# Attention output projection with stationary weights and 512 moving tokens, and the result turned back by TensorE

## Chip, cores and metric

One NeuronCore of a Trainium2 chip runs the whole kernel as one program. The metric is device time in microseconds (us), the median of several executions. Lower is better.

## The reference

A layer in three steps over x (16 sequences of 64 tokens, 256 channels): cross attention over a context of 1601 rows, a gated delta rule block with a SwiGLU part, and a quantised feed-forward part. Each adds to x. Only the last line of the cross attention is touched by the change: the context vectors of 16 heads are mapped to 128 channels each (w_kc_kv) and then to the 256 channels of x (Wo).

```python
def _L0_xattn_ref(hidden_q, kv_c, Wq, w_kc_q, w_kc_kv, W_qr, W_kr, Wo):
    ...
    ctx_c = jnp.einsum('bhsl,bld->bhsd', attn, kv_rope)
    ctx_lat = jnp.einsum('bhsd,hkd->bshk', ctx_c, w_kc_kv)
    out = ctx_lat.reshape(b, s, H * K) @ Wo.T
    return out
...
x = x + _L0_xattn_ref(_layernorm(x, axis=-1), ctx_512, ...)
x = x + _L0_attn_ref(_layernorm(x, axis=-1), ...)
x = x + _L0_ffn_ref(_layernorm(x, axis=-1), ...)
```

B = 16, H = 16 heads, 64 context channels per head, 1024 tokens in all.

## The kernel before

The phases run one after the other, each in a block of its own that ends with a barrier of all engines: load, norm (n1), fold, attention, attention out, norm (n2), gates, delta, norm (n3), SwiGLU (up and down), quantised feed-forward. `resid` holds the 1024 tokens as NT = 8 tiles of P = 128 tokens with D = 256 channels.

`fold_phase` multiplies w_kc_kv and Wo of each head beforehand into one map from 64 context channels to 256 output channels. The map is kept in two float32r parts: `out_hi`, written twice, on partitions 0 to 63 and on 64 to 127 (L396), and the rest `out_lo` on 64 partitions (L398). `attention_phase` leaves the context vectors of all heads in `q_split` [P, tile, head, token]: the high part on partitions 0 to 63, the rest on 64 to 127 (L741 and L808, its last instructions).

`attention_out_phase` (L844 to L867) is the stage that the change rewrites. For each tile of 128 tokens it sums over 16 heads into one PSUM tile `o_sum` [128 tokens, 256 channels]. Each head takes two matmuls: L858 has the head's 128 tokens as weights on all 128 rows and `out_hi` as the moving operand with 256 columns; L859 has the same tokens on 64 rows only and `out_lo` moving. That makes 8 x 16 x 2 = 256 matmuls of 256 columns, each with a weight load of its own. VectorE adds each finished tile to `resid` (L866). Two `o_sum` tiles alternate, so that the next tile is summed while one is added. In the trace, `128*64` stands for a weight load of 128 rows and 64 columns, and `128x256` for an operand of 128 partitions and 256 elements. L52 is the barrier at the end of a phase.

Other stages serve as measures in the prediction: the SwiGLU up projection (L1852, 144 float32r matmuls of 512 columns with 128x128 weights), the SwiGLU down projection (L1862, 256 columns, weights on 128 and sometimes on 64 rows), the attention's scores (L662 and L663, 512 columns in eight pieces of 64), the transposes of float32 tiles (L203, L623), and the fold's plain float32 matmuls (L323).

Of the kernel before, what the change touches and what calls it, by code (L numbers as in the profile page):

```python
# [7 lines left out]
F32 = mybir.dt.float32  # L8
F32R = mybir.dt.float32r
BF16 = mybir.dt.bfloat16  # L10
ALU = mybir.AluOpType
ACT = mybir.ActivationFunctionType
AX_X = mybir.AxisListType.X

P = 128
D = 256
DCH = D // P
B, T = 16, 64
TOK = B * T
NT = TOK // P  # L20

XH, XK, XC, XQ, XR = 16, 128, 64, 192, 64
# [38 lines left out]
def start_at_one(nc, semaphores):  # L61

    with nc.Block() as block:

        @block.sync
        def _(sp):
            for sem in semaphores:
                sp.sem_inc(sem, 1)


def past(count):

    return count + 1
# [136 lines left out]
def fold_phase(nc, w, ident, hi, lo, q_split, out_hi, out_lo):  # L210
# [7 lines left out]
    with ExitStack() as ctx:  # L218
        m = Pools(nc, ctx)
# [17 lines left out]
        turned, rope_copied, kcq_copied, wo_copied = (m.sem("f_" + s) for s in ("turned", "rope_copied", "kcq_copied", "wo_copied"))  # L237
        rope_map_done, rope_map_copied, lat_done, lat_copied = (m.sem("f_" + s) for s in ("rope_map_done", "rope_map_copied", "lat_done", "lat_copied"))
        map_done, map_hi_copied, map_copied = (m.sem("f_" + s) for s in ("map_done", "map_hi_copied", "map_copied"))
        out_done, out_hi_copied, out_copied = (m.sem("f_" + s) for s in ("out_done", "out_hi_copied", "out_copied"))  # L240
        q_done, q_hi_copied, q_copied = (m.sem("f_" + s) for s in ("q_done", "q_hi_copied", "q_copied"))
        start_at_one(nc, m.semaphores)
        block = ctx.enter_context(nc.Block())
        LOADS = 10

        def over_pairs(eng, prologue, maps, turn, queries):

            def step(i, more):
                for p in range(2):
                    n = i * 2 + p  # L250
                    maps(n, p)
                    if more or p == 0:
                        turn(n + 1, i + p, 1 - p)
                    queries(n, p)

            prologue()
            with eng.Fori(0, PAIRS // 2 - 1) as i:
                step(i, True)
            step(PAIRS // 2 - 1, False)

        @block.sync
        def _(sp):
# [23 lines left out]
        def _(pe):  # L286
# [55 lines left out]
            def queries(n):  # L342

                pe.wait_ge(map_copied, past(n + 1))
                for half in range(2):
# [5 lines left out]
                    last.then_inc(q_done, 1)  # L351

            over_pairs(pe, lambda: turn(0, 0, 0), maps, turn, lambda n, p: queries(n))

        @block.scalar
# [29 lines left out]
        @block.vector  # L385
        def _(dve):
            def turn(n, i, p):
                dve.wait_ge(turned, past(n * 3 + 3))
                dve.wait_ge(out_done, past(n))
                nc.vector.tensor_copy(woT[:].rearrange("p a b -> p (a b)"), ps_wo[:]).then_inc(wo_copied, 1)  # L390

            def maps(n, p):
                dve.wait_ge(out_done, past(n + 1))
                maps = ps_out[0:XC, :].rearrange("p (h d) -> p h d", h=2)
                for part in range(2):
                    nc.vector.tensor_copy(out_hi[part * XC:(part + 1) * XC, bass.ds(n * 2, 2), :], maps).then_inc(out_hi_copied, 1)  # L396
                dve.wait_ge(out_hi_copied, past(n * 2 + 2))
                nc.vector.tensor_tensor(out_lo[:, bass.ds(n * 2, 2), :], maps, out_hi[0:XC, bass.ds(n * 2, 2), :],  # L398
                                        ALU.subtract).then_inc(out_copied, 1)
                dve.wait_ge(map_hi_copied, past(n + 1))  # L400
                nc.vector.tensor_tensor(map_lo[:].rearrange("p a b -> p (a b)"), ps_map[:, 0:D],
                                        map_hi[:].rearrange("p a b -> p (a b)"), ALU.subtract).then_inc(map_copied, 1)

            def queries(n, p):
                for half in range(2):
                    for h in range(2):
                        dve.wait_ge(q_hi_copied, past(n * 4 + half * 2 + h + 1))
                        where = (slice(half * 4, (half + 1) * 4), bass.ds(n * 2 + h, 1))
                        q = q_split[0:XC, where[0], where[1], :].rearrange("p b h t -> p b (h t)")
                        rest = q_split[XC:P, where[0], where[1], :].rearrange("p b h t -> p b (h t)")  # L410
                        src = ps_q[h * XC:(h + 1) * XC, half, :].rearrange("p (b t) -> p b t", t=2 * T)
                        last = nc.vector.tensor_tensor(rest, src, q, ALU.subtract)
                    last.then_inc(q_copied, 1)

            over_pairs(dve, lambda: turn(0, 0, 0), maps, turn, queries)
            dve.wait_ge(q_copied, past(PAIRS * 2))

# [423 lines left out]
            over_batches(dve, main, prep0, fin_last)  # L841


def attention_out_phase(nc, ctx_split, out_hi, out_lo, resid):  # L844

    with ExitStack() as ctx:
        m = Pools(nc, ctx)
        sums = [m.ps(f"o_sum{i}", [P, D]) for i in range(2)]
        done, added = m.sem("o_done"), m.sem("o_added")
        block = ctx.enter_context(nc.Block())  # L850

        @block.tensor
        def _(pe):
            for n in range(NT):
                if n >= 2:
                    pe.wait_ge(added, n - 1)
                for h in range(XH):
                    nc.tensor.matmul(sums[n % 2][:], ctx_split[:, n, h, :], out_hi[:, h, :], start=(h == 0), stop=False)  # L858
                    last = nc.tensor.matmul(sums[n % 2][:], ctx_split[0:XC, n, h, :], out_lo[:, h, :], start=False, stop=(h == XH - 1))  # L859
                last.then_inc(done, 1)  # L860

        @block.vector
        def _(dve):
            for n in range(NT):
                dve.wait_ge(done, n + 1)
                nc.vector.tensor_tensor(resid[:, n, :], resid[:, n, :], sums[n % 2][:], ALU.add).then_inc(added, 1)  # L866
            dve.wait_ge(added, NT)  # L867

# [1304 lines left out]
def perceiver_layer_kernel(nc, *args):  # L2175
    ins = dict(zip(_INS + ["cos", "sin"], args))
    out = args[-1]
    cross = {k[len("L0_xattn_"):]: v for k, v in ins.items() if k.startswith("L0_xattn_")}
    delta = {k[len("L0_attn_"):]: v for k, v in ins.items() if k.startswith("L0_attn_")}
    with ExitStack() as ctx:  # L2180
        m = Pools(nc, ctx)
        resid, ident = m.sb("resid", [P, NT, D]), m.sb("ident", [P, P])
        load_phase(nc, ins["x"], resid, ident)

        with ExitStack() as cross_ctx:
            mc = Pools(nc, cross_ctx)
            q_split = mc.sb("q_split", [P, NT, XH, P], F32R)
            out_hi, out_lo = mc.sb("out_hi", [P, XH, D], F32R), mc.sb("out_lo", [XC, XH, D], F32R)
            with ExitStack() as fold_ctx:
                mf = Pools(nc, fold_ctx)  # L2190
                hi, lo = mf.sb("x_hi", [P, DCH, TOK], F32R), mf.sb("x_lo", [P, DCH, TOK], F32R)
                norm_phase(nc, "n1_", resid, ident, hi, lo)
                fold_phase(nc, cross, ident, hi, lo, q_split, out_hi, out_lo)
            attention_phase(nc, ins["ctx_512"], ins["cos"], ins["sin"], ident, q_split)
            attention_out_phase(nc, q_split, out_hi, out_lo, resid)

        with ExitStack() as delta_ctx:
            md = Pools(nc, delta_ctx)
            total = md.sb("total", [P, NT, D])
            hi, lo = md.sb("h_hi", [P, DCH, TOK], F32R), md.sb("h_lo", [P, DCH, TOK], F32R)  # L2200
            g_tok, beta_tok = md.sb("g_tok", [P, NT, GH]), md.sb("beta_tok", [P, NT, GH])
            norm_phase(nc, "n2_", resid, ident, hi, lo, second=1e-5, channel_weight=delta["rms1_w"], rows=total)
            gates_phase(nc, hi, lo, delta["Wa"], delta["Wb"], delta["dt_bias"], delta["A_log"], g_tok, beta_tok)
            delta_phase(nc, delta, ident, hi, lo, g_tok, beta_tok, total)
            norm_phase(nc, "n3_", total, ident, hi, lo, centre=False, channel_weight=delta["rms2_w"])
            swiglu_phase(nc, delta, hi, lo, total, resid)
        quantised_phase(nc, ins["L0_ffn_w1"], ins["L0_ffn_b1"], ins["L0_ffn_w2"], ins["L0_ffn_b2"], ident, resid, out)
# [32 lines left out]
```

## Time and profile before

| | |
|---|---|
| median of 3 runs | 2785.61 us (2781.79 to 2786.69) |
| span of the profiled execution | 2783.3 us |
| PE busy | 2275.0 us (82%) |
| DVE busy | 1320.1 us (47%) |
| ACT busy | 879.4 us (32%) |
| POOL busy | 713.0 us (26%) |
| attention out stage, first matmul to the end of the last add | 1226.38 to 1357.45 us |

The span runs from the first to the last instruction of one profiled execution. PE is TensorE's matmuls, PEld its weight loads, DVE is VectorE, ACT is ScalarE, POOL is GpSimd. A busy PE is not PE at its peak: matmuls are pipelined, and the duration of one includes its way through the array, so the distance from one start to the next tells the rate. The granted clock is a share of 2.4 GHz: 0.50 is 1.2 GHz, 1.00 is 2.4 GHz.

### The profile page before, as it was taken

The page shows a single profiled execution, that of the slowest core. Times are in us where ns is not written, and L with a number is a line of the kernel's source. Part 1 is how long each engine was busy: PE and PEld are TensorE (multiplying, and loading weights), DVE is VectorE, ACT ScalarE, POOL GpSimd, SP SyncE. Part 2 cuts the span into 40 slices and gives each one's busy share as a digit, 9 for nine tenths or more (in the row PEclk, how much of TensorE's full clock was granted, in tenths as well). Part 3 has the DMA queues.
Part 4 walks back from the last instruction along what each step waited for, and adds up shares of the span by engine and source line. Part 5 has one row for each costly group of instructions (what it writes and reads, how often), then busy time and mean ns, then how long its engine had stood idle before and what let it go on. Part 6 is the DMA issues. An engine that isn't in the chain of part 4 may idle for free. (4 is left out here: it accounts for less than half of the span.)

```text
span 2783.3 us, 48329 instructions
## 1 busy us (share of the span) xinstructions
PE 2275.0 (82%) x18595; PEld 1668.8 (60%) x18596; DVE 1320.1 (47%) x1947; ACT 879.4 (32%) x1096; POOL 713.0 (26%) x890
## 2 busy tenths in 40 slices
PE   4859999999999999999637888888888888887564
PEld 3535555555555555565426777777777777777552
DVE  3336544444444444430233555555555555554457
ACT  2223222222222222220132444444444444443325
POOL 0024323233323233210033333333323333322000
PEclk7568656656565655565566888888888888888676
DMA  1120000000000000000001111111111111110010
GB/s 55 53 50 11 11 11 16 11 11 11 10 11 11 11 11 5 4 1 0 2 17 24 24 23 23 23 23 23 23 23 23 23 23 23 23 18 13 32 40 16
DMA packets 210473, 52.96 MB, mean 19 GB/s; under 512 B 184060, under 2 KB 207420, under 8 KB 210364
## 3 DMA queue, kind: packets, MB, share of 16 engines
q1 hardware_dynamic: 210364, 51.33, 8.8%
q8 instruction: 90, 1.47, 0.2%
q14 instruction: 19, 0.16, 0.0%
HBM read 39.75 MB, written 7.34 MB: 17 GB/s over the span
## 5 line engine op out<-in xcount | busy, mean ns | idle before, releaser
L798 DVE TENSOR_REDUCE a_chunk_max<-a_ps_r 128x1 f32<-128x402 f32 x512 | 285.8, 574 | 375.4 <-PE a_ps_r L632 374.5
L766 ACT ACTIVATE a_probs<-a_ps_s 128x1024 f32<-128x1024 f32 (+1 forms) x208 | 212.9, 1023 | 717.9 <-PE a_ps_s L663 717.9
L1598 DVE SCALAR_TENSOR_TENSOR d_conv<-d_pj,d_taps,d_conv 128x496 f32<-128x496 f32 (+5 forms) x384 | 279.4, 732 | 267.1 <-ACT d_conv L1461 258.1
L588 POOL TENSOR_TENSOR a_probs_lo<-a_probs 128x1024 bf16<-128x1024 f32 x96 | 181.7, 1892 | 679.4 <-ACT a_probs L766 671.5
L632 PE MATMUL a_ps_r<-a_k_hi,a_q_max 64*128 64x402 f32 x512 | 310.2, 636 | 28.8 <-DVE q_split L808 20.5
L662 PE MATMUL a_ps_s<-q_split,a_k_hi 128*128 (+2 forms) x416 | 277.4, 667 | 1.3 <-DVE a_q_max L805 1.3
L632 PEld LDWEIGHTS a_ps_r<-a_k_hi,a_q_max 64*128 64x128 f32 x512 | 132.3, 272 | 211.8 <-DVE a_chunk_max L798 164.2
L663 PE MATMUL a_ps_s<-a_q_max,a_k_lo 72*128 72x512 f32 (+1 forms) x416 | 225.5, 542 | 0.7 <-issue 0.7
L1461 ACT ACTIVATE d_conv<-d_pj,d_taps 128x512 f32<-128x512 f32 (+1 forms) x128 | 87.1, 680 | 308.3 <-PE d_pj L1251 308.2
L678 PE MATMUL a_ps_acc<-a_v_hi,a_probs 128*128 128x65 bf16 (+1 forms) x1664 | 178.0, 224 | 0.1
L679 PE MATMUL a_ps_acc<-a_v_lo,a_probs 128*128 128x64 bf16 (+1 forms) x1664 | 177.9, 224 | 0.0
L662 PEld LDWEIGHTS a_ps_s<-q_split,a_k_hi 128*128 128x128 f32 (+1 forms) x416 | 104.1, 250 | 103.1 <-issue 98.2
L827 DVE TENSOR_TENSOR a_probs_lo<-a_probs 128x1024 bf16<-128x1024 f32 (+1 forms) x112 | 136.8, 1221 | 45.9 <-ACT a_probs L766 45.9
L678 PEld LDWEIGHTS a_ps_acc<-a_v_hi,a_probs 128*128 128x128 bf16 (+1 forms) x1664 | 157.0, 120 | 0.5 <-issue 0.5
L679 PEld LDWEIGHTS a_ps_acc<-a_v_lo,a_probs 128*128 128x128 bf16 (+1 forms) x1664 | 156.0, 119 | 0.2
L1179 POOL TENSOR_TENSOR d_decay_m<-d_decay,d_mult 128x1024 f32<-128x1024 f32 x16 | 30.4, 1900 | 418.9 <-DVE d_mult L1616 418.9
L688 PEld LDWEIGHTS a_ps_acc<-a_v_hi,a_probs_lo 128*128 128x128 bf16 (+1 forms) x1664 | 84.7, 117 | 62.1 <-issue 59.4
L663 PEld LDWEIGHTS a_ps_s<-a_q_max,a_k_lo 72*128 72x128 f32 (+1 forms) x416 | 115.0, 277 | 6.9 <-issue 4.3
L1294 PE MATMUL d_r<-ident,d_vs 96*128 96x96 f32 x256 | 39.3, 317 | 93.6 <-DVE d_vn L1639 70.1
L688 PE MATMUL a_ps_acc<-a_v_hi,a_probs_lo 128*128 128x65 bf16 (+1 forms) x1664 | 113.7, 225 | 0.6 <-DVE a_probs_lo L827 0.6
L1260 PE MATMUL d_r<-d_head_sel,d_sq 128*128 128x2 f32 x256 | 72.7, 353 | 32.6 <-ACT d_yb L1488 25.0
L1294 PEld LDWEIGHTS d_r<-ident,d_vs 96*128 96x128 f32 x256 | 31.7, 184 | 100.6 <-DVE d_vn L1639 73.2
(358 smaller groups left out, 4839.0 us busy)
## 6 DMA issues: line engine op xcount, KB each, us to landing
a_kv<-in_ctx_dram SPq DMA_DIRECT2D x16, 384.0 KB
a_q_max<-q_split SPq DMA_DIRECT2D x16, 256.0 KB, 3.3
inv_back<-d_inv_both SPq DMA_DIRECT2D x16, 256.0 KB, 2.0
d_x_both<-inv_back SPq DMA_DIRECT2D x128, 32.0 KB, 2.4
d_raw_v<-in_L_attn_Wv_dram SPq DMA_DIRECT2D x16, 192.0 KB, 2.5
d_raw_g<-in_L_attn_Wg_dram SPq DMA_DIRECT2D x16, 192.0 KB, 2.5
d_raw_o<-in_L_attn_Wo_dram SPq DMA_DIRECT2D x16, 192.0 KB, 2.5
f_wq<-in_L_xattn_Wq_dram SPq DMA_DIRECT2D x8, 256.0 KB
```

The costliest lines, as they stand in the source:

```text
L588: nc.gpsimd.tensor_tensor(probs_lo[0:w, k % 3, :], probs[0:w, (k + p) % 2, :], upper[0:w, (k + p) % 2, :], ALU.subtract).then_inc(s["lo_po ...
L632: last = nc.tensor.matmul(bank[:, 0:MC], q_max[0:XC, p, rows * P:(rows + 1) * P], k_hi[0:XC, p, c * MC:(c + 1) * MC], start=True, stop=True)
L662: nc.tensor.matmul(out, k_hi[:, p, k * P:k * P + w], q, start=True, stop=False)
L663: last = nc.tensor.matmul(out, k_lo[:, p, k * P:k * P + w], q_max[:, p, half * 512:(half + 1) * 512], start=False, stop=True)
L678: nc.tensor.matmul(out, weights, v_hi[0:w, p, k, :], start=(k == 0 and j % 4 == 0), stop=False, skip_group_check=True)
L679: nc.tensor.matmul(out[:, 0:XC], weights, v_lo[0:w, p, k, :], start=False, stop=False, skip_group_check=True)
L688: last = nc.tensor.matmul(acc[:, j // 4, j % 4], probs_lo[0:w, k % 3, j * P:(j + 1) * P], v_hi[0:w, p, k, :], start=False, stop=(k == KT - ...
L766: nc.scalar.activation(probs[0:width(k), (k + p) % 2, :], ps_s[(k + p) % 2][0:width(k), :], ACT.Exp).then_inc(s["exp_done"], 1)
L798: nc.vector.tensor_reduce(chunk_max[:, j // 4, j % 4:j % 4 + 1], bank[:, 0:MC], AX_X, ALU.max).then_inc(s["r_used"], 1)
L827: nc.vector.tensor_tensor(probs_lo[0:w, k % 3, :], probs[0:w, (k + p) % 2, :], upper[0:w, (k + p) % 2, :], ALU.subtract).then_inc(s["lo_dv ...
L1461: nc.scalar.activation(conv[t % 2][0:rows, toks], PJ[0:rows, toks], ACT.Copy, scale=taps[0:rows, t, TAPS - 1:TAPS]).then_inc(s["tap3"], 1)
L1598: ins = nc.vector.scalar_tensor_tensor(out=dst, in0=src[:, :, 0:T - d], scalar=taps[0:rows, t, TAPS - 1 - d:TAPS - d], in1=dst, op0=ALU.mu ...
```

## The change

The two operands change places. The weights are now 128 of the 256 output channels of a head's map, and 512 tokens (four tiles, in four pieces of 128) move. One sum covers 128 channels and 512 tokens, one PSUM bank, and there are four of them: 2 halves of the tokens x 2 halves of the channels, each 16 heads x 2 matmuls, 128 matmuls of 512 columns in all. `out_lo` grows to 128 partitions; GpSimd clears the new ones at the start of the fold phase, so both matmuls of a head now have all 128 rows. ScalarE copies each sum to SBUF (`by_channel`), TensorE turns it back in blocks of 128x128 (16 transposes in all, eight per half of the tokens) into `back`, and VectorE adds two tiles at a time to `resid`. The order on TensorE is project, project, project, turn the first half, project, turn the second half.

```diff
--- before.py
+++ after.py
@@ -239,6 +239,7 @@
         map_done, map_hi_copied, map_copied = (m.sem("f_" + s) for s in ("map_done", "map_hi_copied", "map_copied"))
         out_done, out_hi_copied, out_copied = (m.sem("f_" + s) for s in ("out_done", "out_hi_copied", "out_copied"))
         q_done, q_hi_copied, q_copied = (m.sem("f_" + s) for s in ("q_done", "q_hi_copied", "q_copied"))
+        rest_cleared = m.sem("f_rest_cleared")
         start_at_one(nc, m.semaphores)
         block = ctx.enter_context(nc.Block())
         LOADS = 10
@@ -257,6 +258,11 @@
             with eng.Fori(0, PAIRS // 2 - 1) as i:
                 step(i, True)
             step(PAIRS // 2 - 1, False)
+
+        @block.gpsimd
+        def _(pool):
+            nc.gpsimd.memset(out_lo[XC:P].bitcast(F32), 0.0).then_inc(rest_cleared, 1)
+            pool.wait_ge(rest_cleared, past(1))
 
         @block.sync
         def _(sp):
@@ -395,7 +401,7 @@
                 for part in range(2):
                     nc.vector.tensor_copy(out_hi[part * XC:(part + 1) * XC, bass.ds(n * 2, 2), :], maps).then_inc(out_hi_copied, 1)
                 dve.wait_ge(out_hi_copied, past(n * 2 + 2))
-                nc.vector.tensor_tensor(out_lo[:, bass.ds(n * 2, 2), :], maps, out_hi[0:XC, bass.ds(n * 2, 2), :],
+                nc.vector.tensor_tensor(out_lo[0:XC, bass.ds(n * 2, 2), :], maps, out_hi[0:XC, bass.ds(n * 2, 2), :],
                                         ALU.subtract).then_inc(out_copied, 1)
                 dve.wait_ge(map_hi_copied, past(n + 1))
                 nc.vector.tensor_tensor(map_lo[:].rearrange("p a b -> p (a b)"), ps_map[:, 0:D],
@@ -841,30 +847,59 @@
             over_batches(dve, main, prep0, fin_last)
 
 
-def attention_out_phase(nc, ctx_split, out_hi, out_lo, resid):
+def attention_out_phase(nc, ident, ctx_split, out_hi, out_lo, resid):
 
     with ExitStack() as ctx:
         m = Pools(nc, ctx)
-        sums = [m.ps(f"o_sum{i}", [P, D]) for i in range(2)]
-        done, added = m.sem("o_done"), m.sem("o_added")
+        half_tiles = NT // 2
+        sums = m.ps("o_sums", [P, DCH, TOK])
+        by_channel = m.sb("o_by_channel", [P, DCH, TOK])
+        back = m.ps("o_back", [P, NT, D])
+        summed, copied, turned, added = m.sem("o_summed"), m.sem("o_copied"), m.sem("o_turned"), m.sem("o_added")
         block = ctx.enter_context(nc.Block())
+
+        def tokens(half):
+            return slice(half * 512, half * 512 + 512)
 
         @block.tensor
         def _(pe):
-            for n in range(NT):
-                if n >= 2:
-                    pe.wait_ge(added, n - 1)
+            def project(half, c):
+                out = sums[:, c, tokens(half)]
+                tiles = slice(half * half_tiles, (half + 1) * half_tiles)
                 for h in range(XH):
-                    nc.tensor.matmul(sums[n % 2][:], ctx_split[:, n, h, :], out_hi[:, h, :], start=(h == 0), stop=False)
-                    last = nc.tensor.matmul(sums[n % 2][:], ctx_split[0:XC, n, h, :], out_lo[:, h, :], start=False, stop=(h == XH - 1))
-                last.then_inc(done, 1)
+                    moving = ctx_split[:, tiles, h, :]
+                    nc.tensor.matmul(out, out_hi[:, h, c * P:(c + 1) * P], moving, start=(h == 0), stop=False)
+                    last = nc.tensor.matmul(out, out_lo[:, h, c * P:(c + 1) * P], moving, start=False, stop=(h == XH - 1))
+                last.then_inc(summed, 1)
+
+            def turn(half):
+                pe.wait_ge(copied, half * DCH + DCH)
+                for n in range(half * half_tiles, (half + 1) * half_tiles):
+                    for c in range(DCH):
+                        last = nc.tensor.transpose(back[:, n, c * P:(c + 1) * P], by_channel[:, c, n * P:(n + 1) * P], ident[:])
+                    if n % 2 == 1:
+                        last.then_inc(turned, 1)
+
+            project(0, 0)
+            project(0, 1)
+            project(1, 0)
+            turn(0)
+            project(1, 1)
+            turn(1)
+
+        @block.scalar
+        def _(act):
+            for half in range(2):
+                for c in range(DCH):
+                    act.wait_ge(summed, half * DCH + c + 1)
+                    nc.scalar.activation(by_channel[:, c, tokens(half)], sums[:, c, tokens(half)], ACT.Copy).then_inc(copied, 1)
 
         @block.vector
         def _(dve):
-            for n in range(NT):
-                dve.wait_ge(done, n + 1)
-                nc.vector.tensor_tensor(resid[:, n, :], resid[:, n, :], sums[n % 2][:], ALU.add).then_inc(added, 1)
-            dve.wait_ge(added, NT)
+            for k in range(NT // 2):
+                dve.wait_ge(turned, k + 1)
+                nc.vector.tensor_tensor(resid[:, 2 * k:2 * k + 2, :], resid[:, 2 * k:2 * k + 2, :], back[:, 2 * k:2 * k + 2, :], ALU.add).then_inc(added, 1)
+            dve.wait_ge(added, NT // 2)
 
 
 
@@ -2185,14 +2220,14 @@
         with ExitStack() as cross_ctx:
             mc = Pools(nc, cross_ctx)
             q_split = mc.sb("q_split", [P, NT, XH, P], F32R)
-            out_hi, out_lo = mc.sb("out_hi", [P, XH, D], F32R), mc.sb("out_lo", [XC, XH, D], F32R)
+            out_hi, out_lo = mc.sb("out_hi", [P, XH, D], F32R), mc.sb("out_lo", [P, XH, D], F32R)
             with ExitStack() as fold_ctx:
                 mf = Pools(nc, fold_ctx)
                 hi, lo = mf.sb("x_hi", [P, DCH, TOK], F32R), mf.sb("x_lo", [P, DCH, TOK], F32R)
                 norm_phase(nc, "n1_", resid, ident, hi, lo)
                 fold_phase(nc, cross, ident, hi, lo, q_split, out_hi, out_lo)
             attention_phase(nc, ins["ctx_512"], ins["cos"], ins["sin"], ident, q_split)
-            attention_out_phase(nc, q_split, out_hi, out_lo, resid)
+            attention_out_phase(nc, ident, q_split, out_hi, out_lo, resid)
 
         with ExitStack() as delta_ctx:
             md = Pools(nc, delta_ctx)
```

## Rows read from the trace of the kernel before

**Rows 1.** The page, its first line

```profile
span 2783.3 us, 48329 instructions
```

**Rows 2.** Stretches: busy us and count per engine, then granted clock, DMA

```profile
1226.00:1357.50 131.50, 130.60 (x256) 73.22 (x256) 3.37 (x8) 0.00 (x0) 0.00 (x0) 0.50 0.00 0
2625.50:2630.90 5.40, 5.33 (x13) 4.17 (x14) 0.01 (x1) 0.00 (x0) 0.00 (x0) 0.50 0.00 0
2631.00:2661.00 30.00, 30.00 (x133) 24.55 (x131) 16.56 (x23) 14.69 (x23) 0.00 (x0) 1.00 0.00 1
2665.20:2672.00 6.80, 6.80 (x29) 5.91 (x28) 0.42 (x1) 0.00 (x0) 0.00 (x0) 0.50 0.00 0
```

**Rows 3.** Timeline (start us, us) of the stage that the change rewrites

```profile
1226.38 0.55 PE L858 MATMUL o_sum<-out_hi,q_split 128*128 128x256 f32 x1 [2.52 <-PEq L52]
...
1356.40 0.29 PEld L859 LDWEIGHTS o_sum<-out_lo,q_split 64*128 64x128 f32 x1 [0.22 <-issue]
1356.41 0.58 PE L859 MATMUL o_sum<-out_lo,q_split 64*128 64x256 f32 x1
1357.03 0.42 DVE L866 TENSOR_TENSOR resid<-resid,o_sum 128x256 f32<-128x256 f32 x1 [15.90 <-PE o_sum L859]
```

**Rows 4.** Timeline of the SwiGLU down projection, from 128 to 64 rows

```profile
2665.97 0.41 PE L1862 MATMUL s_down<-s_w_lo,s_p_hi 128*128 128x256 f32 x1
2666.18 0.41 PE L1862 MATMUL s_down<-s_w_hi,s_p_lo 128*128 128x256 f32 x1
2666.53 0.58 PE L1862 MATMUL s_down<-s_w_hi,s_p_hi 64*128 64x256 f32 x1
2666.91 0.41 PE L1862 MATMUL s_down<-s_w_lo,s_p_hi 64*128 64x256 f32 x1
```

**Rows 5.** Timeline of the SwiGLU up projection, first and last of 144

```profile
2625.57 0.79 PE L1852 MATMUL s_up<-h_hi,s_w_hi 128*128 128x512 f32 x1 [13.21 <-DVE s_w_lo L1822]
...
2660.50 0.19 PEld L1852 LDWEIGHTS s_up<-h_hi,s_w_lo 128*128 128x128 f32 x1
2660.73 0.39 PE L1852 MATMUL s_up<-h_hi,s_w_lo 128*128 128x512 f32 x1
2661.15 0.60 ACT L1811 ACTIVATE s_gate<-s_up 128x512 f32<-128x512 f32 x1 [0.73 <-PE s_up L1852]
```

**Rows 6.** Timeline of the scores in attention, full clock

```profile
1215.80 0.40 PE L662 MATMUL a_ps_s<-q_split,a_k_hi 128*128 128x512 f32 x1
1216.03 0.39 PE L663 MATMUL a_ps_s<-a_q_max,a_k_lo 72*128 72x512 f32 x1
```

**Rows 7.** Timeline of float32 transposes and of a 128x512 read from PSUM

```profile
270.60 0.86 PEld L623 LDWEIGHTS a_ps_r<-ident,a_keys 128*128 128x128 f32 x8
271.30 0.60 ACT L739 ACTIVATE a_k_hi<-a_ps_r 128x512 fp32r<-128x512 f32 x1 [0.49 <-PE a_ps_r L623]
...
1221.19 0.69 DVE L832 TENSOR_TENSOR a_outs<-a_ps_acc,a_recip 128x512 f32<-128x512 f32 x1
...
1374.01 3.28 PEld L203 LDWEIGHTS n_turned<-ident,n_centred 128*128 128x128 f32 x16 [17.32 <-DVE n_centred L168]
1376.09 1.11 ACT L196 ACTIVATE h_hi<-n_turned,n_weight 128x1024 fp32r<-128x1024 f32 x1 [7.09 <-PE n_turned L203]
```

**Rows 8.** Stretch of the same eight transposes, columns as in Rows 2

```profile
270.00:271.00 1.00, 1.00 (x26) 0.96 (x23) 0.45 (x3) 0.81 (x1) 0.11 (x1) 1.00 0.00 0
```

**Rows 9.** Timeline of plain float32 matmuls in the fold phase, half clock

```profile
40.12 1.97 PE L323 MATMUL f_ps_out<-f_woT,f_kckv 128*64 128x256 f32 x4
42.02 1.97 PE L330 MATMUL f_ps_small<-f_rope_map,f_kcqT 96*128 96x64 f32 x8
```

**Rows 10.** A POOL memset by its line, and POOL after the fold

```profile
L1132 POOL MEMSET d_af<- x1: 951/951/951, 1411.3 to 1411.3; 128x1024 f32 x1
...
180.53 0.15 POOL L540 MEMSET a_kv<- 128x64 f32 x1 [178.97 <-POOLq L52]
```

## Prediction

> **What bounds the kernel now.** I read the page first, then the stage that the change touches, by stretches and by the timeline. The span is 2783.3 us [rows 1] against a median of 2785.61 us, a difference of 2.3 us that I take as unchanged; savings in the span are taken off the median. The phases follow each other behind barriers, so time saved in one phase comes off the end, unless a later phase is slowed. The attention out stage runs from the first matmul at 1226.38 to the end of the last add at 1357.03 + 0.42 = 1357.45: 131.07 us [rows 3]. In that stretch PE is busy for 130.60 of 131.50 us, VectorE for 3.37, ScalarE, POOL and DMA for nothing [rows 2]. So TensorE alone sets this stage. The reader is to see that "busy" hides two losses there.
>
> The first is the distance between matmuls. 256 of them start within 1356.41 - 1226.38 = 130.03 us, so 130.03 / 255 = 0.51 us each [rows 3]. A matmul of the same 256 columns at the same granted clock of 0.50 follows its neighbour after 0.21 us in the SwiGLU down projection, as long as both use 128 rows (2665.97 to 2666.18) [rows 4]. When the weights go from 128 to 64 rows the distance is 0.35 us to the first such matmul and 0.38 us to the next [rows 4]. The attention out stage changes the row count at every matmul: 128 in L858, 64 in L859. Its weight load takes 0.29 us and starts only 0.01 us before its own matmul [rows 3], and 0.29 + 0.21 = 0.50 is nearly the distance measured: load and stream lie one behind the other. In the SwiGLU up projection, where all loads have 128 rows, the load of 0.19 us starts at 2660.50, 0.23 us ahead of its matmul at 2660.73, beside the one before [rows 5].
>
> The second is the clock: 0.50 for the whole 131 us [rows 2], which is 1.2 GHz. The SwiGLU up projection also began at 0.50, for 5.4 us, and then held 1.00 for 30 us of dense streaming [rows 2].
>
> **The stream of the new stage.** It removes 256 matmuls of 256 columns and adds 128 of 512. The columns streamed stay the same (65,536); what goes is the change of rows, since `out_lo` now has 128 partitions. Turning the operands round saves no column by itself. The nearest rows for the new stream are the SwiGLU up projection's: float32r, 512 columns, 128x128 weights, a new load for each matmul. Its 144 matmuls start within 2660.73 - 2625.57 = 35.16 us, the slow beginning included [rows 5]. The new stage has 16 fewer; at 0.23 us between starts at full clock [rows 6] that is 3.7 us, so 31.5 us from first to last start. Bounds: at half clock a start takes twice the 0.21 us of 256 columns [rows 4], 0.42, so a start of the stage at full clock would save about 13 x (0.42 - 0.23) = 2.5 us (13 matmuls stand in the slow beginning [rows 2]); a slow beginning as long as the 6.8 us in the down projection [rows 2] adds 1.4 / 2 = 0.7 us. No row shows a moving operand in four pieces of 128, 8 KB apart. The nearest has eight pieces of 64 and starts every 0.23 us [rows 6], the far end is plain float32, priced under the rivals. I take 0.23, by the rows that also move float32r in pieces.
>
> A rule of the Trainium skill speaks against this price: "TensorE: Matmul & The Clock Gate", in the section on packing small matmuls, says that a weight load overlaps matmuls in flight only where its row group differs. By it all 128 loads would lie open, and the result would be that of rival three. The up projection's rows do not agree: same rows, and the load beside the matmul [rows 5]; the stage of today, with differing rows, has its loads in the open [rows 3].
>
> **The transposes and the end.** Turning the first half comes between two projections: eight loads at 0.86 / 8 = 0.11 us at full clock [rows 7], 0.9 us in all; at half clock 3.28 / 2 = 1.6 us [rows 7]. Its copies were made during the 32 matmuls of project(1, 0), 32 x 0.23 = 7.4 us against two copies of 0.60, so it waits for nothing. Three of the four ScalarE copies and the first half's adds lie beside TensorE; without that cover the copies would cost 3 x 0.60 = 1.8 us and the adds 2 x 0.69 = 1.4 us.
>
> What stands open is the end, counted from the last matmul's start: 0.42 us until ScalarE begins and 0.60 for its 128x512 copy [rows 5], 0.05 to TensorE (estimate, as between ScalarE and VectorE: the up projection's rows end 0.03 apart), then the transposes. ScalarE read four of them 0.70 us after the first load [rows 7]; two adds of 0.69 us follow one another (the price of a 128x512 read from PSUM with two inputs [rows 7]), and the second four are done by then (0.70 + 0.43 = 1.13 < 1.39). So 0.42 + 0.60 + 0.05 + 0.70 + 2 x 0.69 = 3.15 us. At half clock eight transposes take 2.08 us to the reader [rows 7]: 0.42 + 0.60 + 0.05 + 2.08 + 0.69 = 3.84.
>
> **The small parts.** The memset of `out_lo` covers 64 partitions x 4096 elements. At 0.951 us for 1024 elements [rows 10] that is 3.8 us, on a POOL that does nothing for 178.97 us until the fold phase ends [rows 10]. Hidden; without cover 3.8 us. Three more semaphores cost instructions of a few hundredths each: 0.1 us by estimate, between 0 and 0.3. TensorE's new wait before turn(0) has only transposes and project(1, 1) queued behind it, and is met long before; before turn(1) it is the 0.42 + 0.60 + 0.05 counted above. `by_channel` lives in a phase that holds little else, and nothing is moved past a DMA queue.
>
> **The sum.** 31.5 + 0.9 + 3.15 = 35.5 us, so the stage ends near 1262 instead of 1357.45. 131.07 - 35.5 - 0.1 = 95.5 us saved; 2785.61 - 95.5 = 2690 us. Of that about 76 us (256 x (0.51 - 0.21)) come from the rows alone, some 25 more from the clock, and the transposes and the longer end give 4 back.
>
> **Rivals.**
> One, the clock falls after turn(0). Here eight transposes stood in dense work and the granted clock of that stretch was 1.00 [rows 8], which speaks against it. If it falls, the last 32 matmuls cost 32 x (0.42 - 0.23) = 6.1 us more and the transposes 0.7 + 0.7: 2690 + 7.5 = 2698. The same page of the Trainium skill, in its section on transposes, holds that transposes do not bring the full clock about; here the stretch agrees only in so far as others worked around them. A longer slow beginning lands between the two. 12%.
>
> Two, the clock stays at 0.50 as in the stage of today, which was 99% busy and never rose [rows 2]. Then 127 x 0.42 + 1.6 + 3.84 = 58.8 us, 72.2 saved: 2713. Against it: the up projection has the same matmuls and did rise. 6%.
>
> Three, the loads stay in the open, that is, the change doesn't do what it needs to. Then each matmul costs 0.19 + 0.23 = 0.42: 127 x 0.42 + 0.9 + 3.15 = 57.4, 73.6 saved: 2712. 3%.
>
> Four, slower: the moving operand in pieces far apart streams at the rate of plain float32. Place: all 128 matmuls. Price: the fold's L323, plain float32, takes 42.02 - 40.12 = 1.90 us for two products of 256 columns at half clock [rows 9], so 1.90 us for 512. Then 127 x 1.90 + 1.6 + 3.84 = 247 us, 116 lost: 2901. It decides from (131.07 - 4.1) / 127 = 1.00 us per matmul. Against it: the scores move pieces of 64 at 0.23 us [rows 6]. 2%.
>
> **How the numbers follow.** The forecast has 76%, its rivals 12, 6, 3 and 2, and 1% is left for a gain eaten by a lower clock in the later phases, near 2785. The likeliest is 2690. Its own range: 2.5 less and 1.5 more on the stage, and some 4 us on both sides for the spread of the three runs (4.9 us) and for how the next phases fall against the clock. That is 2683 to 2696; with rival one, 2683 to 2703 holds about 83%. A measurement of this kernel tells about 0.2%, 5.6 us, from no change. Faster by more than that: 97%; within: 1%; slower: 2%.
>
> **What would show it.** In the profile after, matmuls of the stage should start 0.42 us apart for some 5 us and then 0.23 us apart, with loads starting one matmul ahead; the granted clock of the stage should be 1.00 for most of it; 16 transposes at 0.11 us; the last add should end near 1262. Starts 0.42 or more apart at clock 1.00 would mean rival three, 0.42 to the end at 0.50 rival two, and 1 us or more rival four. The prediction is wrong if the stage takes over 45 us or if the phases after it differ by more than 5 us.

## The result and the profile after

The changed kernel takes 2698.22 us in the median of four runs (2692.09 to 2700.41), the kernel before 2786.15 us (four runs beside it): a ratio of 0.9676, 95% interval 0.9657 to 0.9696 (the two medians alone give 0.9684). The forecast was 2690 us with a range of 2683 to 2703. The profiled execution has this span, to be held against [rows 1]:

```profile
span 2696.7 us, 48109 instructions
```

That is 86.6 us less than before. The stage itself lost more than that. The next fence is the timeline of the stage (start us, us, then engine, line and operation): its first matmuls, the turn of the first half, and its end. It answers to [rows 3].

```profile
1235.30 0.77 PE L871 MATMUL o_sums<-q_split,out_hi 128*128 128x512 f32 x1 [2.67 <-PEq L52]
1235.86 0.63 PE L872 MATMUL o_sums<-q_split,out_lo 128*128 128x512 f32 x1
1236.29 0.63 PE L871 MATMUL o_sums<-q_split,out_hi 128*128 128x512 f32 x1
...
1259.22 0.39 PE L871 MATMUL o_sums<-q_split,out_hi 128*128 128x512 f32 x1
1259.22 0.19 PEld L872 LDWEIGHTS o_sums<-q_split,out_lo 128*128 128x128 f32 x1
1259.44 0.39 PE L872 MATMUL o_sums<-q_split,out_lo 128*128 128x512 f32 x1
1259.45 1.02 PEld L879 LDWEIGHTS o_back<-ident,o_by_channel 128*128 128x128 f32 x8
1259.68 1.03 PE L879 MATMUL o_back<-ident,o_by_channel 128*128 128x128 f32 x8
1259.87 0.60 ACT L895 ACTIVATE o_by_channel<-o_sums 128x512 f32<-128x512 f32 x1 [6.66 <-PE o_sums L872]
1260.31 1.29 DVE L901 TENSOR_TENSOR resid<-resid,o_back 128x512 f32<-128x512 f32 x2 [26.11 <-PE o_back L879]
1260.44 0.19 PEld L871 LDWEIGHTS o_sums<-q_split,out_hi 128*128 128x128 f32 x1
1260.47 0.48 PE L871 MATMUL o_sums<-q_split,out_hi 128*128 128x512 f32 x1
...
1267.61 0.39 PE L872 MATMUL o_sums<-q_split,out_lo 128*128 128x512 f32 x1
1268.03 0.60 ACT L895 ACTIVATE o_by_channel<-o_sums 128x512 f32<-128x512 f32 x1 [7.56 <-PE o_sums L872]
1268.68 0.85 PEld L879 LDWEIGHTS o_back<-ident,o_by_channel 128*128 128x128 f32 x8 [1.11 <-ACT o_by_channel L895]
1268.68 1.09 PE L879 MATMUL o_back<-ident,o_by_channel 128*128 128x128 f32 x8 [0.69 <-ACT o_by_channel L895]
1269.37 1.28 DVE L901 TENSOR_TENSOR resid<-resid,o_back 128x512 f32<-128x512 f32 x2 [7.78 <-PE o_back L879]
```

The stage runs from 1235.30 to 1269.37 + 1.28 = 1270.65: 35.35 us instead of 131.07. The reader is to see three things. The second and third matmul start 0.43 us apart (1235.86 to 1236.29), and those before the first turn 0.22 us (1259.22 to 1259.44). The loads start one matmul ahead: the load at 1259.22 starts with one matmul and belongs to the next, at 1259.44. And the end takes 3.04 us from the last matmul's start at 1267.61. The clock stands in the stretches of the stage (busy us and count of PE, PEld, DVE, ACT and POOL, then the granted clock, DMA share and GB/s), which answer to [rows 2]:

```profile
1235.20:1240.60 5.40, 5.30 (x13) 4.19 (x14) 0.00 (x0) 0.00 (x0) 0.00 (x0) 0.50 0.00 0
1241.00:1259.00 18.00, 18.00 (x81) 14.86 (x81) 0.00 (x0) 1.20 (x2) 0.00 (x0) 1.00 0.00 1
1259.00:1261.00 2.00, 2.00 (x14) 1.76 (x13) 0.69 (x2) 0.60 (x1) 0.00 (x0) 1.00 0.00 0
1261.00:1270.80 9.80, 8.08 (x39) 6.30 (x37) 1.88 (x3) 0.60 (x1) 0.00 (x0) 1.00 0.00 0
```

It is 0.50 for the first 5.4 us, as at the start of the SwiGLU up projection, then 1.00 to the end, through both turns (1259 to 1261 and 1268.7 to 1269.5) as well. The clearing of `out_lo` ran at the start of the fold phase beside the first loads and took 3.51 us (forecast 3.8):

```profile
27.32 3.51 POOL L264 MEMSET out_lo<- 64x4096 f32 x1 [25.77 <-POOLq L63]
```

What doesn't fit is the time before the stage: it began at 1235.30 instead of 1226.38 [rows 3], 8.92 us late. After the stage both kernels need the same: 2783.3 - 1357.45 = 1425.85 us before, 2696.7 - 1270.65 = 1426.05 us after. So 95.7 us were won in the stage and 8.9 us lost ahead of it. 5.2 us of these came up at the end of the fold phase (the attention phase's first load of `a_kv` is issued at 189.35 instead of 184.16), the other 3.7 in the attention phase. Stretches at the end of the fold phase, before and then after, columns as above:

```profile
165.00:170.00 5.00, 4.63 (x28) 3.33 (x28) 2.71 (x4) 1.84 (x4) 0.00 (x0) 1.00 0.01 3
170.00:175.00 5.00, 2.55 (x14) 1.80 (x13) 1.99 (x5) 1.57 (x3) 0.00 (x0) 1.00 0.00 0
175.00:180.00 5.00, 1.86 (x6) 1.05 (x6) 1.91 (x3) 1.18 (x2) 0.00 (x0) 0.69 0.00 0
```

```profile
165.00:170.00 5.00, 5.00 (x19) 2.99 (x18) 1.71 (x3) 1.56 (x3) 0.00 (x0) 0.55 0.02 3
170.00:175.00 5.00, 3.70 (x17) 3.33 (x17) 2.14 (x4) 0.66 (x2) 0.00 (x0) 0.50 0.00 0
175.00:180.00 5.00, 2.89 (x7) 1.78 (x8) 1.38 (x2) 1.19 (x2) 0.00 (x0) 0.50 0.00 0
```

From 165 to 175 us the granted clock was 1.00 in one execution and 0.50 to 0.55 in the other. Whether the change does that, or chance, is the second question of the experiments.

### The profile page after: what moved, and what is told of

It is laid out like the page before. It is cut to its first block and busy times, and to the rows that moved or that the text cites. A ratio compares the mean times of both kernels' runs of the same rounds, so it can differ in the third digit from the quotient of the medians.

```text
span 2696.7 us, 48109 instructions
## 1 busy us (share of the span) xinstructions
PE 2182.0 (81%) x18484; PEld 1625.0 (60%) x18484; DVE 1321.3 (49%) x1943; ACT 882.5 (33%) x1100; POOL 716.8 (27%) x891
## 5 line engine op out<-in xcount | busy, mean ns | idle before, releaser
L1295 PE MATMUL d_r<-d_head_sel,d_sq 128*128 128x2 f32 x256 | 72.7, 354 | 32.6 <-ACT d_yb L1523 25.0
```

## The experiments

**What made the stage shorter?** Theory rows: the alternation of 128 and 64 rows kept every load in the open, that is, the load didn't run beside the matmul ahead of it, and the stream sparse; padding `out_lo` ends it. Theory shape: 512 moving columns per load hide the load, which 256 don't. Three kernels tell these apart.

*e1: only the rows.* The operands as before, `out_lo` on 128 partitions, cleared as in the change:

```diff
-   last = nc.tensor.matmul(sums[n % 2][:], ctx_split[0:XC, n, h, :], out_lo[:, h, :], ...)
+   last = nc.tensor.matmul(sums[n % 2][:], ctx_split[:, n, h, :], out_lo[:, h, :], ...)
```

> The operands stay as before (tokens as weights, 256 columns moving, no transposes); only out_lo has 128 partitions, cleared by GpSimd, and L859's matmul has 128 rows. Theory rows (the change of row count at every matmul keeps the loads in the open, and the sparse stream keeps the clock down): the stage streams the same 65,536 columns at 0.12 us per 256 once the clock is up, 31.5 us from first to last start as in the changed kernel, plus 1.04 us to the end of the last add: 32.6 us instead of 131, total about 98 us under before. Theory shape (512 columns per load are what hides the loads): 256 columns don't cover a load of 0.19 to 0.29 us, the stage stays at 100 us or more and the total within 30 us of before.

Measured: 2690.56 us (2688.95 to 2698.14), 0.9661 of before (0.964 to 0.9682). Its stage goes from 1231.79 to 1265.54, 33.75 us. Timeline and stretches:

```profile
1231.79 0.55 PE L864 MATMUL o_sum<-out_hi,q_split 128*128 128x256 f32 x1 [2.51 <-PEq L52]
...
1261.92 0.28 PE L865 MATMUL o_sum<-out_lo,q_split 128*128 128x256 f32 x1
1261.92 0.19 PEld L864 LDWEIGHTS o_sum<-out_hi,q_split 128*128 128x128 f32 x1
1262.04 0.28 PE L864 MATMUL o_sum<-out_hi,q_split 128*128 128x256 f32 x1
...
1264.80 0.28 PE L865 MATMUL o_sum<-out_lo,q_split 128*128 128x256 f32 x1
1265.12 0.42 DVE L872 TENSOR_TENSOR resid<-resid,o_sum 128x256 f32<-128x256 f32 x1 [3.42 <-PE o_sum L865]
```

```profile
1231.80:1237.00 5.20, 5.20 (x24) 5.20 (x25) 0.00 (x0) 0.00 (x0) 0.00 (x0) 0.50 0.01 3
1237.20:1264.80 27.60, 27.60 (x233) 27.60 (x231) 2.95 (x7) 0.00 (x0) 0.00 (x0) 1.00 0.00 1
```

A matmul of 256 columns starts every 0.12 us and its load of 0.19 us starts with the matmul ahead of it: 256 columns do hide the load. The clock rises as in the changed kernel, after 5.2 us. Theory shape falls. Turning the operands is not what brought the gain; the stage without it is 1.6 us shorter. Two numbers of the expectation were off: the stage takes 33.75 us instead of 32.6, because first and last start lie 33.01 us apart (1231.79 to 1264.80) and not 31.5, and the median lies 94.4 us under that of before (2784.92 us in these runs), not 98.

*e2: turned, but with 64 rows again.* The changed kernel, the second matmul of each head on 64 rows:

```diff
+   moving_hi = ctx_split[0:XC, tiles, h, :]
-   last = nc.tensor.matmul(out, out_lo[:, h, c * P:(c + 1) * P], moving, ...)
+   last = nc.tensor.matmul(out, out_lo[0:XC, h, c * P:(c + 1) * P], moving_hi, ...)
```

> The changed kernel, but the second matmul of each head reads only 64 rows of out_lo and of the tokens, so that the row count changes at every matmul again, with 512 columns moving. Theory rows: each load lies open again, 0.19 + 0.23 = 0.42 us a matmul at full clock or 0.29 + 0.43 = 0.72 at half clock: the stage takes 57 us or 97 us instead of 35.4, the total 22 or 61 us over the changed kernel. Theory shape: 512 columns hide the load whatever the rows, the stage takes 35 to 37 us.

Measured: 2751.66 us (2748.95 to 2759.95), 0.9878 of before (0.9856 to 0.99). The stage takes 97.62 us (1230.15 to 1327.77), the half-clock case of theory rows. Timeline and stretches:

```profile
1250.38 0.29 PEld L872 LDWEIGHTS o_sums<-q_split,out_hi 128*128 128x128 f32 x1 [0.44 <-issue]
1250.38 0.79 PE L872 MATMUL o_sums<-q_split,out_hi 128*128 128x512 f32 x1
1251.10 0.28 PEld L873 LDWEIGHTS o_sums<-q_split,out_lo 64*128 64x128 f32 x1 [0.44 <-issue]
1251.10 0.79 PE L873 MATMUL o_sums<-q_split,out_lo 64*128 64x512 f32 x1
```

```profile
1230.00:1240.00 10.00, 9.85 (x14) 4.01 (x14) 0.00 (x0) 0.00 (x0) 0.00 (x0) 0.50 0.00 0
1240.00:1300.00 60.00, 60.00 (x85) 23.92 (x85) 0.00 (x0) 1.52 (x3) 0.00 (x0) 0.50 0.00 0
1300.00:1328.00 28.00, 26.35 (x48) 11.90 (x46) 2.75 (x4) 0.87 (x2) 0.00 (x0) 0.50 0.00 0
```

Each load of 0.29 us starts with its own matmul, and the matmuls stand 0.72 us apart, 0.29 + 0.43. With 512 columns the loads lie as open as in [rows 3], and the clock doesn't rise in the stage. Its median lies 33.3 us under that of before, as much as the stage is shorter (131.07 - 97.62 = 33.45). The expectation had 61 us over the changed kernel; against its first median, from other runs, it is 53.4.

*e3: 64 rows kept, but grouped.* The kernel before, the 16 matmuls on 128 rows of a tile first, then its 16 on 64 rows:

```diff
                 for h in range(XH):
                     nc.tensor.matmul(sums[n % 2][:], ctx_split[:, n, h, :], out_hi[:, h, :], ...)
+                for h in range(XH):
                     last = nc.tensor.matmul(sums[n % 2][:], ctx_split[0:XC, n, h, :], out_lo[:, h, :], ...)
```

> The kernel before, out_lo still on 64 rows, but the 16 matmuls of 128 rows of a tile come first and its 16 of 64 rows after them: 16 changes of the row count in the stage instead of 255. Theory rows: about 31.5 us of stream plus 16 changes of 0.1 to 0.3 us, 33 to 37 us with the end; total about 95 us under before. Theory shape: no gain, 131 us. If 64-row loads were slow in themselves and not their alternation, half the stage would stay slow: about 80 us.

Measured: 2694.9 us (2693.37 to 2696.52), 0.9668 of before (0.9651 to 0.9686); the stage takes 39.27 us (1233.61 to 1272.88). Groups of 16 on TensorE:

```profile
1233.61 3.75 PE L858 MATMUL o_sum<-out_hi,q_split 128*128 128x256 f32 x16 [2.52 <-PEq L52]
1237.29 3.78 PE L860 MATMUL o_sum<-out_lo,q_split 64*128 64x256 f32 x16
1241.00 3.78 PE L858 MATMUL o_sum<-out_hi,q_split 128*128 128x256 f32 x16
1244.71 2.55 PE L860 MATMUL o_sum<-out_lo,q_split 64*128 64x256 f32 x16
1247.19 2.17 PE L858 MATMUL o_sum<-out_hi,q_split 128*128 128x256 f32 x16
1249.29 2.17 PE L860 MATMUL o_sum<-out_lo,q_split 64*128 64x256 f32 x16
1251.38 2.17 PE L858 MATMUL o_sum<-out_hi,q_split 128*128 128x256 f32 x16
```

Groups on 64 rows take as long as groups on 128 (3.71 us each from 1237.29 on at half clock; 2.10 and 2.09 us from 1247.19 on at full clock), so 64 rows are not slow in themselves; only the change costs. At half clock a group of 16 takes 3.71 us, against 16 x 0.2133 = 3.41 by the spacing within a group (0.21 in [rows 4]): 0.30 us a change. At full clock it is 2.10 - 16 x 0.12 = 0.18 us. Both are about one load, 0.29 and 0.19 us: each change leaves one load in the open. Fifteen changes make some 3 us. Another 3 us went into the beginning, which stayed at half clock for some 12 us here (the group at 1244.71 is the one in which it rises), instead of 5.3. With that the stage lies above the 33 to 37 us expected; the longer beginning was not foreseen, and why it is longer stays open. Only the order of the sum was changed in e3, no matmul was altered, nor a byte of memory added, and it has nearly the whole gain.

Not every change of rows costs this. The scores in attention alternate between 128 and 72 rows, and start 0.23 us apart [rows 6]. Their loads, in the kernel before:

```profile
1215.57 0.19 PEld L662 LDWEIGHTS a_ps_s<-q_split,a_k_hi 128*128 128x128 f32 x1
1215.80 0.19 PEld L663 LDWEIGHTS a_ps_s<-a_q_max,a_k_lo 72*128 72x128 f32 x1
```

The load of 72 rows at 1215.80 starts with the matmul of 128 rows and belongs to the one at 1216.03. What the runs show holds for 128 and 64 rows; why 72 rows behave otherwise no run shows.

**Why is the start of the stage 8.9 us late?** Theory memset: the clearing in the fold phase unsettles that phase every time. Theory spread: where the clock rises in the fold and attention phases differs from one execution to the next, whatever the kernel. The kernels: e4, the kernel before with the clearing alone; e5, the changed kernel again; e6, e1 again; e7, the changed kernel with the clearing in the load phase; e8, the kernel before again.

e4's edit is the clearing of the change in the kernel before, with `out_lo` on 128 partitions and `out_lo[0:XC]` in L859:

```diff
+        @block.gpsimd
+        def _(pool):
+            nc.gpsimd.memset(out_lo[XC:P].bitcast(F32), 0.0).then_inc(rest_cleared, 1)
+            pool.wait_ge(rest_cleared, past(1))
...
+   last = nc.tensor.matmul(sums[n % 2][:], ctx_split[0:XC, n, h, :], out_lo[0:XC, h, :], ...)
```

> The kernel before with only the change's memset and its semaphore in the fold phase and the wider out_lo; the attention out stage is that of before (131 us). In the changed kernel's profile the stage itself took 35.4 us as forecast, but began 8.9 us later (1235.30 instead of 1226.38): 5 us were lost at the end of the fold phase and 4 in attention, both at a lower granted clock. Theory memset (the added instructions delay or unsettle the fold phase every time): the stage begins near 1235 here too and the total is 5 to 9 us over before. Theory spread (where the clock rises and falls in fold and attention differs from one execution to the next): no steady difference, the total within 0.2% of before, and the stage begins anywhere from 1224 to 1237.

Measured: 2790.58 us (2780.4 to 2795.93, 12 runs), before 2784.92 (2781.78 to 2808.72, 17 runs); ratio 1.0004 (0.9986 to 1.0023). Its stage began at 1237.42, 11 us late. By the start this looks like the memset. The totals don't decide: the medians lie 5.7 us apart, the means 1.8 us, and the interval of the ratio reaches from 3.9 us less to 6.4 us more. e5 and e6 are unaltered repeats; e7's edit, which also takes the clearing out of the fold phase:

```diff
 def load_phase(nc, x, resid, ident, out_lo):
...
             pool.wait_ge(ident_ready, 1)
+            nc.gpsimd.memset(out_lo[XC:P].bitcast(F32), 0.0).then_inc(rest_cleared, 1)
+            pool.wait_ge(rest_cleared, 1)
```

> The changed kernel once more, unaltered, to see how steady its total and the start of its stage are. Its first profile had the stage at 35.4 us but everything before it 8.9 us late. Theory spread: the median over these runs comes down towards 2690 to 2694, and the stage begins at another time than 1235. Theory memset (the clearing in the fold phase costs 5 to 9 us every time): the median stays at 2698 and the stage begins near 1235 again.

> The operands as before, out_lo on 128 rows, no transposes, in more rounds and beside the changed kernel on one chip. Its stage took 33.7 us, the changed kernel's 35.4. If only the stages differ, its total is 1.7 us under the changed kernel's, less than can be told; if turning the operands gained anything on the whole, it is over it.

> The changed kernel with the clearing of out_lo's upper rows moved from the fold phase to the load phase at the start, where GpSimd also waits for nothing; the fold phase is then that of before. Theory memset: the total is 5 to 9 us under the changed kernel's, near 2690, and the stage begins near 1226. Theory spread: within 5 us of the changed kernel on the same chip, with the stage beginning anywhere from 1226 to 1237.

> The kernel before once more, unaltered, for a second profile: when does its attention out stage begin? Theory spread: not at 1226.4 again but up to 10 us later or a little earlier. Theory memset: 1226 again, within 1 us.

Measured on one chip: e5 2699.1 us (2694.63 to 2706.22), e6 2697.24 (2694.26 to 2700.94), e7 2697.35 (2687.15 to 2701.34), before 2790.41 (2781.83 to 2795.15, 9 runs). Ratios: 0.9677 (0.9652 to 0.9703), 0.967 (0.9647 to 0.9692), 0.9659 (0.9632 to 0.9686). The kernel before in its second profile, first and last lines of its stage:

```profile
1237.07 0.55 PE L858 MATMUL o_sum<-out_hi,q_split 128*128 128x256 f32 x1 [2.52 <-PEq L52]
...
1367.71 0.42 DVE L866 TENSOR_TENSOR resid<-resid,o_sum 128x256 f32<-128x256 f32 x1 [15.90 <-PE o_sum L859]
```

The same program, not one instruction altered, began its stage at 1237.07 instead of 1226.38 and needed 2793.9 us instead of 2783.3. It issued the first load of `a_kv` at 187.85, 3.7 us late; the other 7.0 us came up in attention. Its stretches at the end of the fold phase:

```profile
165.00:170.00 5.00, 5.00 (x19) 3.08 (x17) 2.02 (x3) 1.56 (x3) 0.00 (x0) 0.50 0.00 0
170.00:175.00 5.00, 3.70 (x15) 3.31 (x15) 1.83 (x4) 0.66 (x2) 0.00 (x0) 0.50 0.01 3
175.00:180.00 5.00, 2.89 (x8) 1.75 (x7) 1.38 (x2) 1.18 (x2) 0.00 (x0) 0.75 0.00 0
```

They are like those of the changed kernel, not like those of its own first profile. From 165 to 175 us all nine later profiles stand at 0.50 to 0.55, with the clearing in the fold phase and without it (e3, e7, e8); the first profile alone stood at 1.00 there. All ten profiles, from the same two lines each and the span:

| | clearing in fold | stage begins | stage takes | from its end to the end |
|---|---|---|---|---|
| before | no | 1226.38 | 131.07 | 1425.85 |
| before again (e8) | no | 1237.07 | 131.06 | 1425.8 |
| e3, grouped | no | 1233.61 | 39.27 | 1421.8 |
| e7, clearing early | no | 1240.21 | 35.39 | 1422.6 |
| after | yes | 1235.30 | 35.35 | 1426.05 |
| after again (e5) | yes | 1236.09 | 35.57 | 1425.7 |
| e1, only the rows | yes | 1231.79 | 33.75 | 1423.9 |
| e1 again (e6) | yes | 1236.22 | 33.76 | 1423.3 |
| e2, turned, 64 rows | yes | 1230.15 | 97.62 | 1424.1 |
| e4, memset only | yes | 1237.42 | 131.06 | 1422.4 |

Starts without the clearing in the fold phase lie between 1226.38 and 1240.21, with it between 1230.15 and 1237.42. Theory memset, as a cost of 5 to 9 us every time, falls: e7 has the fold phase of before and began latest of all. Theory spread holds for the start: one kernel gave 1226.38 and 1237.07. The profile on which the prediction was built was the earliest of the ten. Expectations were missed here as well. e5 was to come down towards 2690 to 2694 by theory spread and stayed at 2699.1; here the kernel before rose as well (2790.41), and the difference of the two, 91.3 us, is what can be compared. And e7 was to begin by 1237 and began at 1240.21 (e4 and e8 passed their limits by under 1 us). What stays open is whether a few us of the late start belong to the changed kernel for good: its two medians lie 87.9 and 91.3 us under those of before, against some 95.6 us in the stage, and the intervals of the ratio (2786.15 x (1 - 0.9696) = 84.7 to 2786.15 x (1 - 0.9657) = 95.6 us; 2790.41 x 0.0297 = 82.9 to 2790.41 x 0.0348 = 97.1 us) take in both answers. By their medians the other kernels with a shorter stage also saved less than the stage, by 0.2 us (e2) to 4.1 us (e6).

**Which version is best?** On one chip e6 lies 1.9 us under e5, and their stages differ by 1.8 us (33.76 and 35.57). In total time that is less than these runs can tell; the stage, alike in both profiles of each kernel to 0.2 us, tells it. It is also the simpler one: no transposes, no copies, two PSUM tiles of 256 columns instead of two of 2048.

## Why the prediction was right, and where it was off

**The stage.** The sum was 35.5 us, measured were 35.35 and 35.57. For the stream 31.5 us were forecast between first and last start; they lie 1267.61 - 1235.30 = 32.31 us apart, with the turn in between. For the turn 0.9 us were forecast; the next projection's first matmul starts 1.03 us after the last one before, 0.80 more than a spacing of 0.23. That leaves 31.5 for the stream. For the end 3.15 us were forecast and 3.04 measured. The 0.1 us put down for three semaphores shows in no run. The unpriced operand, four pieces of 128 tokens 8 KB apart, streams at 0.227 us per 512 columns, the rate of the rows taken for it. The copies and the first adds were covered: the copy at 1259.87 and the adds at 1260.31 lie beside the last projection.

**The split of the gain.** The prediction gives about 76 us to the rows, some 25 to the clock, and 4 back for the transposes and the longer end. That had the mechanism right, but it adds up to 97 and not to the 95.5 of the sum: from its own terms the clock is worth some 22 us (130.03 - 76.8 - 31.5) and 3 are given back (0.9 + 3.15, less the 1.04 that the end takes already in [rows 3]). e2 shows that the row changes open the loads and that the clock then stays low, with 512 columns too; e1 that the rows alone give the stage all of its gain and 1.6 us more. That the open loads, and no other effect of the row changes, hold the clock down was not tested by itself. That the clock's share would also come without turning was only implied by the prediction ("Turning the operands round saves no column by itself"), and e1 shows it. Turning did save something else: the stream takes 31.5 us with 128 starts of 512 columns and 33.0 in e1 with 256 starts of 256. So the turn and the longer end cost some 3.1 us against e1 (0.80, and 3.04 instead of 0.74), and 1.5 of them come back.

**The rivals.** Rival one did not come about: the clock did not fall in the turn, and the stretch from 1259 to 1261 is at 1.00. Its price, 2698 us, is the time that was measured, but by coincidence. Starts of 0.23 us at clock 1.00 exclude rivals two and three in the changed kernel. Yet e2 is very nearly both at once, loads in the open at 0.50: 97.6 us. The two were priced singly at 58.8 and 57.4 us; as the loads in the open are what thins the stream out, they belong together, and the worst case of rivals two and three was priced too low. Rival four is excluded by the same rows. The Trainium skill's rule ("TensorE: Matmul & The Clock Gate", on packing small matmuls), by which loads overlap only where the row group differs, does not fit these runs: with equal rows the load runs beside the matmul (after and e1). With changing rows it doesn't (before and e2), which that "only" leaves possible. One measure was misread: the 6.8 us at half clock in the down projection [rows 2], taken as the bound of a slow beginning, are a fall of the clock within that phase, whose matmuls started 0.12 us apart from 2664.20 on. It entered the upper bound of the stage with 0.7 us only.

**The total.** 2690 was forecast and 2698 measured. The step that failed is the one that took the rest of the program as fixed: "time saved in one phase comes off the end, unless a later phase is slowed". No later phase was slowed (1425.85 and 1426.05 us from the end of the stage to the end, inside the 5 us that the prediction allowed), but the fold and attention phases ahead did not stay: the stage began 3.8 to 13.8 us later than 1226.38 in all nine other profiles, the unaltered kernel's among them. The term that was too small is "some 4 us on both sides for the spread of the three runs (4.9 us)". In 17 runs on one chip the kernel before went from 2781.78 to 2794.55 and once to 2808.72.

That the first profile was an early one explains the start, not the whole miss of the total. The forecast was taken off the median of before, 2785.61, and that was no low one: 2786.15 was measured beside the changed kernel, and 2784.92 in the 17 runs. What fell short is the saving, 87.9 us instead of 95.5. Whether that is spread, or a lasting cost of a few us, the runs leave open. The range held because rival one had pulled its upper end to 2703, not for a reason that came true: without it the range ended at 2696. That is luck.

## What to carry to other kernels

Look at the row counts of neighbouring matmuls before their shapes: where weight loads start with their own matmul instead of beside the one ahead, an alternation of 128 and 64 rows may be the cause (128 and 72 rows did no harm here), and padding with zeros or grouping by row count mends it without any new layout. A change that does several things at once should be tried one thing at a time: here the zero padding was all of the gain, and the turned layout with its transposes cost 1.6 to 1.8 us of stage. Build a forecast of a total on more than one profile, or give the untouched phases the spread that repeated runs show.

## What the runs showed of the hardware

A change between 128 and 64 rows costs by itself: 0.30 us at half clock and 0.18 us at full clock per change where it comes every 16 matmuls (e3), and the whole load where it comes at every matmul (0.29 of 0.72 us in e2). A change between 128 and 72 rows left the load beside the matmul ahead (the scores in attention, 0.23 us from start to start at full clock). The clock stayed at 0.50 through the 97 us of the stage in e2, with a matmul started every 0.72 us, each load in the open, and TensorE busy throughout. In the one profile of e3 the half-clock beginning lasted about twice as long as in e1 and after (some 12 us against 5.3), though only a change every 3.7 us set it apart. And the fold and attention phases together, with not an instruction altered, differed by 10.7 us between two executions; from 165 to 175 us, at the end of the fold phase, the granted clock was 1.00 in one and 0.50 in the other.
